# Epsilon in the first statistics, stacks filled in two halves of the keys, and no masked maxima

### Which function is being tuned?

```python
def _layernorm(x, axis=-1, eps=1e-05):
    m = jnp.mean(x, axis=axis, keepdims=True)
    v = jnp.var(x, axis=axis, keepdims=True)
    return (x - m) / jnp.sqrt(v + eps)

# tokens x: (4, 512); C = 256, 16 heads of 16 channels
h = one_hot(x, 8000) @ e
n = _layernorm(h)
q, k, v = ((n @ W.T).reshape(B, S, H, Hd) for W in (Wq, Wk, Wv))
energy = jnp.einsum('bqhd,bkhd->bhqk', q, k)
attn = jax.nn.softmax(energy / jnp.sqrt(jnp.float32(D)), axis=-1)      # D = 256
h = h + jnp.einsum('bhqk,bkhd->bqhd', attn, v).reshape(B, S, D)
x = _layernorm(h)
x_prev = jnp.concatenate([jnp.zeros((B, 1, C), x.dtype), x[:, :-1, :]], axis=1)
xr = mu_r * x + (1.0 - mu_r) * x_prev
xk = mu_k * x + (1.0 - mu_k) * x_prev
r = jax.nn.sigmoid(jnp.einsum('btc,dc->btd', xr, W_r))
k = jnp.einsum('btc,dc->btd', xk, W_k)
h = h + r * jnp.einsum('btc,dc->btd', jnp.square(jax.nn.relu(k)), W_v)
```

### What was edited?

- The epsilon of the first normalisation is placed as three more columns of the statistics, so the aggregate gives the variance with it; the separate addition goes. Tile 0 is scaled in two halves, and tile 3 is scaled by VectorE instead of ScalarE, behind the second part of Q0.
- The transfers of the constants and the ones are issued after the second and the last gather.
- The order of transposes, projections and copies is another, with 86 warming matmuls instead of 98 and 6 instead of 12.
- The first-channel keys' copies into the stack (three of them) are issued in two halves of the keys, over the queues of SyncE and GpSimd.
- The masked queries and their matmuls go: the first two maxima use the stacks too.
- The first group's maxima are split by VectorE instead of GpSimd. Their transfer is issued behind two copies of the second channel half instead of four, that of the second group behind all copies.
- The values' projections stand at other places between the maxima, and so do the halo's tasks.

```diff
@@ -52,13 +52,11 @@
 NM = 2
 MAX_SLOTS = 3
 KM = MAX_SLOTS * D
-WARMING = 98
+WARMING = 86
 SPREAD = 1 << 13
 
 
-MASKED = 2
-MASKED_TERMS = ((0, 0), (1, 0), (0, 1))
-VALUES_AFTER = {(-1, 2): 2, (-1, 3): 1, (-1, 5): 1, (-1, 7): 2, (-1, 8): 2}
+VALUES_AFTER = {(-1, 0): 2, (-1, 2): 2, (-1, 6): 4}
 WQ, WK, WV, WR, WF, WO = range(6)
 HALO = TQ
 QUAD = 32
@@ -90,7 +88,7 @@
 SHARED = sorted([(MT_AT[G], "mT", G) for G in range(GROUPS)] + [(OT_AT[G], "oT", G) for G in range(GROUPS)]
                 + [((STEPS - 2, MIDDLE), "halo_col", 0)])
 
-HALO_TASKS = [((-1, GH), "halo_s", 0), ((0, END), "halo_pT", 0), ((1, MIDDLE), "halo_sums", 0),
+HALO_TASKS = [((-1, GH), "halo_s", 0), ((0, MIDDLE), "halo_pT", 0), ((1, MIDDLE), "halo_sums", 0),
               ((2, MIDDLE), "halo_row", 0)]
 
 
@@ -100,7 +98,7 @@
            + 2 * [range(NT), range(0)])
 PLACES = ([(-1, n) for n in range(AHEAD + 1)]
           + [(s, place) for s in range(STEPS + STEPS_OF + 1) for place in (MIDDLE, END)])
-SHARED_AT = {at: [(kind, i) for a, kind, i in HALO_TASKS + SHARED if a == at] for at in PLACES}
+SHARED_AT = {at: [(kind, i) for a, kind, i in SHARED + HALO_TASKS if a == at] for at in PLACES}
 
 
 def build(nc, ids, e, w, mu, consts_in, out):
@@ -130,14 +128,13 @@
         h_all = sb("h_all", [P, NT, C])
         h_known = sb("h_known", [P, NQ, C])
         xc, xn, xnT = sb("xc", [P, NT, C]), sb("xn", [P, NT, C]), sb("xnT", [P, NC, T])
-        stats = sb("stats", [P, NT, 6])
+        stats = sb("stats", [P, NT, 9])
         mean_var = sb("mean_var", [P, NT, 2])
-        veps, rstd = sb("veps", [P, NT]), sb("rstd", [P, NT])
+        rstd = sb("rstd", [P, NT])
         q_full, k_full = sb("q_full", [P, NC, TQ]), sb("k_full", [P, NC, T])
         q_part, k_part = sb("q_part", [P, NC, 3, TQ], BF16), sb("k_part", [P, NC, 3, T], BF16)
         q_rest, k_rest = sb("q_rest", [P, NC, TQ]), sb("k_rest", [P, NC, T])
         q_stack, k_stack = sb("q_stack", [P, H, TQ], BF16), sb("k_stack", [P, H, T], BF16)
-        q_masked = sb("q_masked", [P, MASKED, 2, P], BF16)
         v_aug = sb("v_aug", [P, NT, H, VW])
         neg_max = sb("neg_max", [P, MAXIMA])
         m_part = sb("m_part", [P, GROUPS, NM, GH], BF16)
@@ -192,17 +189,18 @@
         ids_ready, known_ready, half_ready = sem("ids_ready"), sem("known_ready"), sem("half_ready")
         ones_ready, ones_filled, v_ones = sem("ones_ready"), sem("ones_filled"), sem("v_ones")
         gathered = sems("gathered", NT)
-        ln1_stats, ln1_aggr, ln1_veps, ln1_rstd, ln1_centred, ln1_done = (
-            sem(f"ln1_{n}") for n in ("stats", "aggr", "veps", "rstd", "centred", "done"))
+        eps_placed, ln1_done_dve = sem("eps_placed"), sem("ln1_done_dve")
+        ln1_stats, ln1_aggr, ln1_rstd, ln1_centred, ln1_done = (
+            sem(f"ln1_{n}") for n in ("stats", "aggr", "rstd", "centred", "done"))
         xT_full, xnT_ready = sem("xT_full"), sem("xnT_ready")
         unit_full, part0_ready, unit_out = sem("unit_full"), sem("part0_ready"), sem("unit_out")
 
         part1_ready, rest_ready, k0_rest = sem("part1_ready"), sem("rest_ready"), sem("k0_rest")
         q0_part2, k0_part2, part2_late = sem("q0_part2"), sem("k0_part2"), sem("part2_late")
         v_full, v_ready = sem("v_full"), sem("v_ready")
-        masked_ready = sem("masked_ready")
         filled_max, filled = sems("filled_max", NC), sems("filled", NC)
         filled_max_other, filled_pool = sems("filled_max_other", NC), sem("filled_pool")
+        filled_late = sem("filled_late")
         mx_ready, mx_reduced = sem("mx_ready"), sem("mx_reduced")
         m_first, m_split, m_filled = sem("m_first"), sem("m_split"), sems("m_filled", GROUPS)
         st_ready, exp_done = sem("st_ready"), sem("exp_done")
@@ -249,12 +247,12 @@
 
         block = ctx.enter_context(nc.Block())
 
-        def fill(engine, c, is_k, part, slot, signal):
+        def fill(engine, c, is_k, part, slot, signal, keys=slice(None)):
 
             stack, parts = (k_stack, k_part) if is_k else (q_stack, q_part)
             first = slot if slot < MAX_SLOTS else KM + slot - MAX_SLOTS
-            engine.dma_start(stack[first:first + (D - 1) * MAX_SLOTS + 1:MAX_SLOTS, c * NH:(c + 1) * NH, :],
-                             parts[:, c, part, :]
+            engine.dma_start(stack[first:first + (D - 1) * MAX_SLOTS + 1:MAX_SLOTS, c * NH:(c + 1) * NH, keys],
+                             parts[:, c, part, keys]
                              ).then_inc(signal, 16)
 
 
@@ -269,23 +267,25 @@
             nc.sync.dma_start(id_i[:], ids).then_inc(ids_loaded, 16)
             for m in (WQ, WK):
                 nc.sync.dma_start(wT[:, m], w[:, m]).then_inc(w_loaded[m], 16)
+            sp.wait_ge(gathered[1], 16)
+            nc.sync.dma_start(consts[:], consts_in).then_inc(consts_loaded, 16)
+            sp.wait_ge(gathered[NT - 1], 16)
+            nc.sync.dma_start(wT[:, WV], w[:, WV]).then_inc(w_loaded[WV], 16)
+            nc.sync.dma_start(mu_c[:], mu).then_inc(mu_loaded, 16)
             sp.wait_ge(ones_ready, 1)
             nc.sync.dma_start(k_stack[KS:KS + NM, :, :], ones[:, :].unsqueeze(1).broadcast_to([NM, H, T])
                               ).then_inc(ones_filled, 16)
-            nc.sync.dma_start(consts[:], consts_in).then_inc(consts_loaded, 16)
-
-            sp.wait_ge(gathered[NT - 1], 16)
-            nc.sync.dma_start(wT[:, WV], w[:, WV]).then_inc(w_loaded[WV], 16)
-            nc.sync.dma_start(mu_c[:], mu).then_inc(mu_loaded, 16)
 
             sp.wait_ge(part0_ready, Q0 + 1)
             fill(nc.sync, 0, False, 0, 0, filled_max[0])
             sp.wait_ge(part1_ready, Q0 + 1)
             fill(nc.sync, 0, False, 1, 2, filled_max[0])
+            sp.wait_ge(part0_ready, K0A + 1)
+            fill(nc.sync, 0, True, 0, 0, filled_max[0], slice(0, TQ))
             sp.wait_ge(part0_ready, K0B + 1)
-            fill(nc.sync, 0, True, 0, 0, filled_max[0])
+            fill(nc.sync, 0, True, 0, 0, filled_late, slice(TQ, T))
             sp.wait_ge(part1_ready, K0B + 1)
-            fill(nc.sync, 0, True, 1, 1, filled_max[0])
+            fill(nc.sync, 0, True, 1, 1, filled_max[0], slice(TQ, T))
             fill(nc.sync, 0, False, 1, 3, filled[0])
             fill(nc.sync, 0, False, 0, 4, filled[0])
             fill(nc.sync, 0, True, 1, 3, filled[0])
@@ -295,20 +295,20 @@
             sp.wait_ge(part1_ready, K1 + 1)
             fill(nc.sync, 1, True, 0, 0, filled_max[1])
             fill(nc.sync, 1, True, 1, 1, filled_max[1])
+            sp.wait_ge(taken["mT"], 1)
+            fill_maxima(nc.sync, 0)
             sp.wait_ge(part1_ready, Q1 + 1)
             fill(nc.sync, 1, False, 0, 0, filled_max[1])
             fill(nc.sync, 1, False, 1, 2, filled_max[1])
-            sp.wait_ge(taken["mT"], 1)
-            fill_maxima(nc.sync, 0)
             fill(nc.sync, 1, True, 1, 3, filled[1])
             fill(nc.sync, 1, True, 0, 5, filled[1])
             fill(nc.sync, 1, False, 1, 3, filled[1])
             fill(nc.sync, 1, False, 0, 4, filled[1])
-            sp.wait_ge(taken["mT"], 2)
-            fill_maxima(nc.sync, 1)
             sp.wait_ge(part2_late, 2)
             fill(nc.sync, 1, False, 2, 5, filled[1])
             fill(nc.sync, 1, True, 2, 4, filled[1])
+            sp.wait_ge(taken["mT"], 2)
+            fill_maxima(nc.sync, 1)
             for G in range(2, GROUPS):
                 sp.wait_ge(taken["mT"], G + 1)
                 fill_maxima(nc.sync, G)
@@ -338,8 +338,8 @@
             pool.wait_ge(half_ready, 2)
 
             for t in range(NT):
-                pool.wait_ge(ln1_veps, t + 1)
-                nc.gpsimd.tensor_tensor(rstd[:, t:t + 1], veps[:, t:t + 1], half[:], ALU.pow).then_inc(ln1_rstd, 1)
+                pool.wait_ge(ln1_aggr, t + 1)
+                nc.gpsimd.tensor_tensor(rstd[:, t:t + 1], mean_var[:, t, 1:2], half[:], ALU.pow).then_inc(ln1_rstd, 1)
 
             def halves_of_k0():
                 whole, parts = k_full[:, 0, :], k_part[:, 0]
@@ -371,16 +371,19 @@
 
             pool.wait_ge(part0_ready, Q0 + 1)
             fill(nc.gpsimd, 0, False, 0, 1, filled_max_other[0])
+            pool.wait_ge(part0_ready, K0A + 1)
+            fill(nc.gpsimd, 0, True, 0, 2, filled_max_other[0], slice(0, TQ))
+            pool.wait_ge(part1_ready, K0A + 1)
+            fill(nc.gpsimd, 0, True, 1, 1, filled_max_other[0], slice(0, TQ))
+            pool.wait_ge(part0_ready, K0B + 1)
+            fill(nc.gpsimd, 0, True, 0, 2, filled_max_other[0], slice(TQ, T))
             without_first_part(Q0, 1)
-            pool.wait_ge(part0_ready, K0B + 1)
-            fill(nc.gpsimd, 0, True, 0, 2, filled_max_other[0])
             third_part(Q0, 1, q0_part2)
             halves_of_k0()
             pool.wait_ge(k0_part2, 1)
             fill(nc.gpsimd, 0, True, 2, 4, filled_pool)
             without_first_part(K1, 2)
             third_part(K1, 2, part2_late)
-            split_max(0)
             without_first_part(Q1, 3)
```

(100 more changed lines are left out.)

### Where does the old version spend its time?

One profiled execution on the slowest core, in us unless ns is written; L12 is line 12 of the kernel. 1 busy time (PEld: TensorE's weight loads), 2 busy tenths in 40 slices (PEclk: granted clock), 3 DMA queues, 4 the chain that ended last, 5 costly groups with the idle time before them and its releaser, 6 DMA issues.

```text
span 67.8 us, 1838 instructions; the slowest of 8 cores (66.0 to 67.8 us)
## 1 busy us (share of the span) xinstructions
PE 59.1 (87%) x698; PEld 42.9 (63%) x698; DVE 45.3 (67%) x111; ACT 36.7 (54%) x80; POOL 30.7 (45%) x65
## 2 busy tenths in 40 slices
PE   0899939869999999979999999999989999978930
PEld 0899927749965335626657666665558966956820
DVE  2273293917998787477987678787775758956760
ACT  0070245478276004298287797874869768627400
POOL 5178842527998991200202084838779166030000
PEclk9999999999999999999999999999999999999999
DMA  0577640502599998530414050500000000000022
GB/s 0 67 190 176 159 102 5 156 0 77 151 149 210 227 139 92 141 99 4 112 23 141 6 158 7 155 6 0 11 0 1 10 0 0 0 0 0 0 77 77
DMA packets 5194, 4.96 MB, mean 73 GB/s; under 512 B 978, under 2 KB 4210, under 8 KB 5186
## 3 DMA queue, kind: packets, MB, share of 16 engines
q1 hardware_dynamic: 4578, 3.81, 25.3%
q0 software_dynamic: 320, 0.85, 5.8%
q10 hardware_dynamic: 288, 0.20, 2.2%
HBM read 2.18 MB, written 0.26 MB: 36 GB/s over the span
## 4 chain that ended last, share of the span: by engine, by line
PE 55%; DVE 11%; DMA 10%; POOL 7%; issue 7%; ACT 5%; POOLq 1%; DVEq 0%; ACTq 0%
PE ps_st L931 11%; PE ps_mx L910 10%; DMA h_all<-e,id_c 7%; PE ps_pv L951 7%; PE ps_st L871 5%; DVE neg_max L656 4%; POOL h_all L335 3%; DMA id_i<-ids 3%; ACT probs L577 3%; PE ps_st L862 3%; PE ps_mx L862 2%; PE ps_mx L898 2%; PE ps_bg L973 2%; PE ps_st L1026 2%; POOL rden L412 2%
## 5 line engine op out<-in xcount | busy, mean ns | idle before, releaser
L656 DVE TENSOR_REDUCE neg_max<-ps_mx 128x1 f32<-128x512 f32 x32 | 20.8, 685 | 6.6 <-PE ps_mx L910 6.6
L577 ACT ACTIVATE probs<-ps_st 128x1024 f32<-128x1024 f32 x16 | 16.1, 1020 | 2.6 <-PE ps_st L931 2.2
L910 PE MATMUL ps_mx<-k_stack,q_stack 96*128 96x512 bf16 (+1 forms) x30 | 9.8, 382 | 0.7 <-DVE neg_max L656 0.4
L931 PE MATMUL ps_st<-q_stack,k_stack 98*128 98x128 bf16 x128 | 9.6, 220 | 0.0
L842 PE MATMUL ps_mx<-ident_b 128*128 128x128 bf16 x110 | 7.9, 244 | 1.9 <-POOL ident_b L329 1.9
L931 PEld LDWEIGHTS ps_st<-q_stack,k_stack 98*128 98x128 bf16 x128 | 7.8, 99 | 1.9 <-issue 1.7
L842 PEld LDWEIGHTS ps_mx<-ident_b 128*128 128x128 bf16 x110 | 7.7, 112 | 1.9 <-POOL ident_b L329 1.9
L367 POOL CAST m_part<-neg_max 128x4 bf16<-128x4 f32 x8 | 1.5, 187 | 14.5 <-DVE neg_max L656 14.5
L951 PE MATMUL ps_pv<-probs,v_aug 128*32 128x128 f32 x192 | 7.5, 278 | 0.1
L951 PEld LDWEIGHTS ps_pv<-probs,v_aug 128*32 128x32 f32 x192 | 4.6, 109 | 2.6 <-issue 2.0
L910 PEld LDWEIGHTS ps_mx<-k_stack,q_stack 96*128 96x128 bf16 (+1 forms) x30 | 2.8, 96 | 4.2 <-DVE neg_max L656 2.2
(11 more groups left out here) (152 smaller groups left out, 106.3 us busy)
## 6 DMA issues: line engine op xcount, KB each, us to landing
wT<-w SPq DMA_DIRECT2D x6, 256.0 KB, 3.1
k_stack<-k_part SPq DMA_DIRECT2D x9, 128.0 KB, 3.2
q_stack<-q_part SPq DMA_DIRECT2D x10, 64.0 KB, 3.2
k_stack<-k_part POOLq DMA_DIRECT2D x2, 128.0 KB, 3.4
k_stack<-k_part ACTq DMA_DIRECT2D x1, 128.0 KB, 5.3
q_stack<-mT SPq DMA_DIRECT2D x8, 2.0 KB
out<-y SPq DMA_DIRECT2D x1, 128.0 KB, 1.8
out<-y SPq DMA_DIRECT2D x2, 64.0 KB, 1.6
```

What stands on the lines that cost most here:

```text
L577: nc.scalar.activation(probs[:, first:first + PAIR].rearrange("p h t q -> p (h t q)"), ps_st[s % 2][:].rearrange("p h t q -> p (h t q)"), ...
L656: nc.vector.tensor_reduce(neg_max[:, n:n + 1], ps_mx[n % 2][:], AX.X, ALU.max, negate=True).then_inc(mx_reduced, 1)
L910: mm(ps_mx[n % 2][:], q_stack[0:rows, head, own(t)], k_stack[0:rows, head, :], start=True, stop=True).then_inc(mx_ready, 1)
L931: last = mm(ps_st[s % 2][:, i, kt, :], k_stack[0:KS + NM, g * GH + h, own(kt)], q_stack[0:KS + NM, g * GH + h, own(t)], start=True, stop=True)
```

### How fast was the old version?

| what | value |
|---|---|
| time, median of 3 runs | 69.51 us (69.41 to 70.49) |
| the profiled execution's own time | 69.59 us |
| its span, slowest core | 67.8 us (cores: 66.0 to 67.8) |
| TensorE matmul busy | 59.1 us, 87% |
| VectorE busy | 45.3 us, 67% |
| ScalarE busy | 36.7 us, 54% |
| GpSimd busy | 30.7 us, 45% |
| granted TensorE clock | 0.995 to 1.0 |

### What was predicted before the run?

Bound: the chain from normalising to stack copies, then TensorE until the transposed scores. Masked matmuls and earlier transfer, overlapping, 0.7 us, plus 0.2 us start, less 0.2 us waits: 0.7 us off 69.51, so 68.8 us (67.9 to 69.7).

### Did it help?

New time over old: 1.0488, so slower.

The changed kernel takes 72.58 us (median of 4 runs, 72.06 to 73.70) against 69.46 us before (the three runs of the table above and a fourth of 68.89 us), a ratio of 1.0488 with a 95% interval of 1.0363 to 1.0613: slower by 4.9%. The prediction was 68.8 us. The clocks of single cores are the subject here, so executions in which one die was slower than the other are counted in the table of the experiments too, while the ratio is of undisturbed executions alone; of the kernel before with its masked maxima removed, and of it with its values moved, every execution was such a one, and of the untouched kernel run beside them none was.

The account below looks back on a forecast made before the run.

Parts of the forecast that it names:

- TensorE works on: Between the early maxima: four values' groups ahead of the seventh maximum idle VectorE about 1 us, but keep TensorE busy.
- The start: First normalisation and gathers: no separate epsilon, constants' transfer off the queue ahead; 0.3 us gained for both, 0.2 us net.
- The last keys: Second half of the keys, behind tile 3's later scaling: no earlier than 16.38 us, perhaps 0.3 us later.
- The landing of the last key copies: Stack copies before the first maximum: last halves land near 20.5 us, with two values' matmul groups before them as cover.
- The masked maxima: First two maxima on TensorE: six wide matmuls, 1.46 us, become two stacked ones of about 0.39 us each; 0.7 us saved.
- The first maxima's transfer: Behind the splitting, moved from GpSimd to VectorE: issued at 25.1 us instead of 25.74 us.
- New waits on second-half copies: TensorE's waits for second-channel-half copies that are issued later: 0.2 us lost.
- The strongest way to the other side: Second and third step: second-half copies and second maxima's transfer land late, about 1 us wait outweighs savings; 70.2 us.

### Why was the prediction wrong?

**The main cause of the measured slowdown is TensorE's clock.** The change moved and removed wide work of TensorE between 19 and 34 us and put waits into it, and in every execution one to three cores then spent several microseconds at 1.2 GHz; the slowest core sets the time. The number that shows it best is from the kernel before with only the values' projections put where the change puts them: cores that kept the clock took 66.3 to 67.3 us, as without the edit (66.0 to 67.1 us), but two to six cores in each of six executions lost clock, and the kernel took 74.79 us instead of 68.83 us. Run beside it, seven executions of the kernel before kept a mean clock of 0.995 or more on every core. With only the masked maxima removed from the kernel before, TensorE waited 2.4 us for the key copies, five to eight cores lost clock, and the kernel took 81.50 us. In the changed kernel itself the split is: typical cores at full clock from 66.5 to 67.8 us, 1.3 us of path, and the slowest, fallen core 2.4 to 4.1 us behind them (70.2 us in the profile). In its profile core 3 fell at about 23.2 us, after a wait of 0.89 us for the key copies, and core 4 at about 30.8 us, where narrow matmuls had run since 27.5 us; which edit brought the second fall isn't shown.

The Trainium skill tells of this in the page "TensorE: Matmul & The Clock Gate", section "HAM oscillation — how this bites in real kernels": waits for DMA between stretches of matmuls let the clock drop, and what follows begins cold. The trace agrees in part. With the masked maxima removed from the kernel before, five of eight cores lost clock after waits of 2.28 to 2.42 us (on core 1 four matmuls then took 1.77 instead of 1.03 us), but three cores waited as long and kept it, and the clock fell 0.5 to 1.5 us after the wait and not in it. In the kernel with only the values moved the waits before the fall were 0.73 and 0.34 us on core 2, and in the changed kernel core 4 lost clock with waits of 0.21 and 0.23 us in the 2 us before.

Point by point; times of one core are of core 2, which kept its clock before and after:

- *The prediction had no term for the clock.* It read 0.995 to 1.0 for every core before, and priced each move of TensorE work by its duration at full clock. "TensorE works on", said of the four values' groups gathered in one place, was true of their own 1.99 us. What it missed is the stretch from which they were taken. This is the step that failed: by an estimate from the slowest core at full clock in the profile (68.2 us, and 1.9 us around the span) the kernel would have taken 70.1 us without the falls, so the falls are about 2.5 us of the 3.8 us of error.
- *The core that was read.* The rest of the error is path: typical full cores lost 1.3 us where 0.7 us of gain was forecast. All times that the forecast started from were read from core 7, the slowest of the profile before. There VectorE had waited 1.03 us for the third tile of embedding rows, which no other core did, and everything behind it came 1.0 us or more late: the first step at 28.42 us, on the other cores at 26.61 to 27.32 us.
- *The start, put at 0.3 us of gain for dropping the separate epsilon addition and issuing the constants later.* The direction was right for tile 0 and the size too small: its transpose came 0.8 us earlier (9.58 against 10.39 us). Half of tile 0 is scaled first now, and fewer warming matmuls stand ahead of the transpose; before, tile 0 was ready at 10.07 us and the warming still ran. None of it reached the last keys. The prediction itself said that later keys eat this gain, and still added 0.2 us of it to its sum.
- *The last keys, put at up to 0.3 us later.* They came 1.1 us later (16.23 against 15.12 us): tile 3 was scaled at 14.12 us instead of 12.71 us, behind the query's second part on VectorE. The landing of the last key copies, put near 20.5 us, was right (20.4 us) by luck: it was counted from core 7's late keys. The two values' groups ahead of the first maximum ended at 19.74 us and did not cover the copies: TensorE waited 0.85 us, and 0.81 to 1.10 us on the other cores. The sum had nothing for this wait.
- *The masked maxima, put at 0.7 us saved.* TensorE did less, and it did not matter: the saved time was spent waiting for the copies. With the masked maxima back in the changed kernel full cores took 67.9 us, against 67.8 us without.
- *The first maxima's transfer, expected 0.6 us earlier (25.1 us instead of 25.74 us, both by core 7).* It was issued at 25.79 us, before at 24.41 us: 1.4 us later. The splitting began that much later (23.92 against 22.56 us), as the first maximum had waited for the copies. It also took longer: two operations on four columns took VectorE 0.57 and 0.59 us, where GpSimd had needed 0.18 and 0.20 us, and TensorE waited 0.67 us for them.
- *New waits on second-half copies, put at 0.2 us.* The third step waited 0.20 us for the second maxima's transfer, which is now issued behind all copies. With 52 more warming matmuls in the kernel this wait was 0.6 to 1.2 us on five of eight cores of the profile, as the issues ahead of it took up to 3.5 us.
- *The strongest way to the other side* named these transfers, a wait of about 1 us for them, and 70.2 us. The full cores of the changed kernel would give nearly that, 70.1 us, but by luck: the wait that it named was 0.28 us at most, and 1.0 us of the lag was there when the first step began (27.93 against 26.97 us). It still missed the clock.

What was tried against the explanation: filling two gaps of TensorE with 22 warming matmuls did not help (74.45 us, one to six fallen cores); in the profile the clock then fell later, after 31 us on five cores and at 11.5 us on one. Filling all stretches, with 52 more warming matmuls, brought the falls down to one core per execution, but the fillers and a wait behind them cost the full cores 1.8 us, 73.40 us in all. So fillers lower the number of falls, and no run here shows a changed kernel that keeps its clock.

Open: the changed kernel with the values, or the values and the masked maxima, back in their places was not run. Each of the two edits lowers the clock by itself in the kernel before; with the masked maxima alone put back the changed kernel still took 72.32 us. How much of its clock loss is the values' share, and whether something else of the change lowers the clock too, isn't settled. The later place of the second maxima's transfer was not tried alone either. The falls at 11.5 to 11.7 us, seen in the profiles of two variants of the changed kernel and not in that of the kernel before, may come from the shorter warming, which was not tried alone.

### What carries over to other kernels?

In a kernel with thin margins, price a move of TensorE work twice: by the path, and by what is left in the stretch that it leaves. Spread wide matmuls over waits and narrow matmuls, rather than gather them where they fit. When a kernel of several cores gets slower, look first at each core's span and granted clock: if cores at full clock are as fast as before, the time is lost in the clock and not in the path. Before the times of one core are put into a forecast, see whether that core had a delay that the others had not. A small operation is not moved to VectorE for its speed before asking what GpSimd does at that time.

### What did the runs show of the hardware?

- Reordering the values' projections alone in the kernel before, with the same matmuls and a path of the same length, took the mean clock of two to six cores per execution to 0.906 to 0.975, in all six executions. It is not the same core each time, so one profile of one core can miss it.
- On core 3 of the changed kernel the clock fell in a stretch (22 to 24 us) of which the profile shows TensorE busy for 1.88 of 2 us, mostly with matmuls of 48 rows and with weights of 32 columns. The wait was before it, 0.9 us at 19.8 us. A busy TensorE in the profile did not tell where the clock would stay.
- VectorE's operations on 128x4 elements ended with the operation of GpSimd that ran beside them. Core 2 of the changed kernel, VectorE and then GpSimd:

```profile
23.92 0.57 DVE L791 CAST m_part<-neg_max 128x4 bf16<-128x4 f32 x1
24.52 0.59 DVE L793 TENSOR_TENSOR m_part<-neg_max,m_part 128x4 bf16<-128x4 f32 x1
```

```profile
23.31 1.15 POOL L361 TENSOR_TENSOR k_part<-k_rest,k_part 128x512 bf16<-128x512 f32 x1
24.42 0.67 POOL L355 TENSOR_TENSOR q_rest<-q_full,q_part 128x256 f32<-128x256 f32 x1
```

The first ends at 24.49 us and GpSimd's at 24.46 us, the second at 25.11 us and GpSimd's at 25.09 us. On the other seven cores too both ended 0.01 to 0.03 us behind GpSimd's. In the changed kernel with two gaps filled, on core 4, the second of them began just ahead of GpSimd's next operation and took 0.16 us. The Trainium skill, page "SBUF — State Buffer", section "SBUF: two separate sides", says of VectorE's operations with two inputs in SBUF, and of those in a mode that uses two ports, that they share a pair of ports with GpSimd, and whichever of the two engines starts first holds it for the whole instruction. The trace agrees: VectorE's operation ended just behind the one that had started first.

- Copying the keys in halves did not shorten the copy that counts: the chain of the changed kernel's core 2 shows 3.18 us from the end of its issue at 17.2 us to the landing, against medians of 3.0 us (core 2) and 3.2 us (core 7) for whole copies from the same queue before.
